# Two-layer model on one core: in the first mixer the normalised input is made by GpSimd and turned by a transposing DMA; in the second expert stage the last half-batches are finished by VectorE

### What does this kernel compute?

```
x = x + mixer0(ln_c(x))            # mLSTM: up-projection, 4-tap convolution, silu, decayed attention, down-projection
t = tokens(x); t = t + experts0(ln_t(t))
x = x + mixer1(ln_c(x))            # attention over tokens
t = tokens(x); t = t + experts1(ln_t(t))

ln_c(v) = (v - mean(v)) / sqrt(var(v) + 1e-6)      # over the 256 channels
mixer0:  up = xs @ W_up.T;  x_m, z = up[..., :512], up[..., 512:];  ... ; v from x_m by Wv; gates from q, k, v
experts: 2 of 8 experts by batch;  y = sum_e w_e * (gelu(xf @ W1_e + b1_e) @ W2_e + b2_e)
         out = layer_norm(y + x) * gamma + beta
```

### Which lines change?

For units 2 to 7 of mixer0, POOL writes `xn` (4 operations), ACT rounds it to f16 in one operation of 128x1024, POOL subtracts for the low part (2 operations), and SP issues one transposing DMA of 128x2048 f16 from the staging buffer `xs16` (the memory of `unr_last`) to `xn16`. Its two waits are on the low part and on the readers of `xn16` two units back. The 8 transposes, the 2 claims of a ring bank, the 2 rounding operations of ACT and the 2 subtractions of DVE go. Units 0 and 1 are prepared as before.

In the second expert stage (`out is not None`), half-batch 6 is normalised as half-batch 7 is: DVE centres its four tiles ahead of the last half-batch and scales one in each step of it, POOL keeps the root and one addition to X a tile, and ACT's four operations and POOL's eight by gamma and beta go. DVE makes the very last addition to X.

```diff
@@ -178,6 +178,8 @@
         uvar, uneg, ubias = (sb(n, [P, 2]) for n in ("uvar", "uneg", "ubias"))
         unr, acc = sb("unr", [P, 2, C]), sb("acc", [P, C])
         unr_last = sb("unr_last", [P, 4, C])
+        xs16 = unr_last[:, :, :].rearrange("p n c -> p (n c)").bitcast(F16).rearrange(
+            "p (a k j t) -> p a k j t", a=2, k=KC, j=TU)
         den, vsum, vroot = (sb(n, [P, 2 * NH]) for n in ("den", "vsum", "vroot"))
         gv32 = sb("gv32", [P, MC, 40])
 
...
@@ -203,6 +205,8 @@
         gate_n, ends_ready, heads_read = sem("gate_n"), sem("ends"), sem("heads_read")
         init_done, consts_hi = sem("init_done"), sem("consts_hi")
         ring_full = sem("ring_full")
+        x_low, xn_pool, xn_high = sem("x_low"), sem("xn_pool"), sem("xn_high")
+        xt_in = [sem(f"xt_in{i}") for i in range(2)]
         x_stats, x_rstd, xn_ready, xt_hi, xt_lo = (sem(n) for n in ("x_stats", "x_rstd", "xn", "xt_hi", "xt_lo"))
         conv_init, conv_done, xa_hi, xa_lo, sz_ready = (sem(n) for n in (
             "conv_init", "conv_done", "xa_hi", "xa_lo", "sz"))
...
@@ -338,6 +342,13 @@
                 load(slice(b * NT, (b + 1) * NT), x_in[b + 1])
             for b in range(B + 1):
                 sp.wait_ge(x_in[b], 16)
+            for u in range(2, NU):
+                sp.wait_ge(x_low, u - 1)
+                sp.wait_ge(v_ready, TU * (u - 1))
+                sp.dma_start_transpose(xn16[u % 2][:, :, :, :].rearrange("p a k (j t) -> p (a k j) t", t=P),
+                                       unr_last[:, :, :].rearrange("p n c -> p (n c)").bitcast(F16)).then_inc(xt_in[u % 2], 16)
+            for i in range(2):
+                sp.wait_ge(xt_in[i], 16 * (NU // 2 - 1))
 
         @block.tensor
         def _(pe):
...
@@ -361,8 +372,10 @@
                 o = claim("up", u, m)
                 if u == 0 and m == 0:
                     pe.wait_ge(wm_ready, 1)
-                if m == 0:
+                if m == 0 and u < 2:
                     pe.wait_ge(xt_lo, KC * u + KC)
+                elif m == 0:
+                    pe.wait_ge(xt_in[u % 2], 16 * (u // 2))
                 for k in range(KC):
                     t = product3(pe, o[:, :], [wup[:, a, k, m * P:(m + 1) * P] for a in (0, 1)],
                                  [xn16[u % 2][:, a, k, :] for a in (0, 1)], k == 0, k == KC - 1)
...
@@ -715,9 +728,6 @@
 
                 if on:
                     scores(g + 7)
-                if nxt2:
-                    turn_x(u + 2, 0)
-                    turn_x(u + 2, 1)
                 if on:
                     turn(2 * u, 0)
                     turn(2 * u, 1)
...
@@ -768,6 +778,13 @@
                 for j in range(TU) if u else range(TU // 2, TU):
                     act.activation(xn[:, j, :], X[:, TU * u + j, :], ACT.Identity, scale=rstd[:, j:j + 1],
                                    bias=xbias[:, j:j + 1]).then_inc(xn_ready, 1)
+
+            def high_split(u):
+                act.wait_ge(xn_pool, u - 1)
+                if u >= 3:
+                    act.wait_ge(xt_in[(u - 1) % 2], 16 * ((u - 1) // 2))
+                act.activation(xs16[:, 0, :, :, :], xn[:, :, :].rearrange("p j (k t) -> p k j t", k=KC),
+                               ACT.Identity).then_inc(xn_high, 1)
 
             def high_x(u, i):
                 act.wait_ge(ring_full, full("xt", u, i))
...
@@ -985,7 +1002,7 @@
                 if old:
                     high_h(2 * u - 1)
                 if nxt2:
-                    normalise(u + 2)
+                    high_split(u + 2)
                 if u == 0:
                     act.wait_ge(wd_in, 16)
                     act.activation(wdn[:, 0, :, :], s_wdn[:, :, :], ACT.Identity).then_inc(wd_hi, 1)
...
@@ -1009,9 +1026,6 @@
                 if old:
                     token_norm(2 * u - 2)
 
-                if nxt2:
-                    high_x(u + 2, 0)
-                    high_x(u + 2, 1)
                 if nxt:
                     read_values(k + 4)
                 if nxt2:
...
@@ -1042,11 +1056,27 @@
         def _(pool):
             def x_root(u):
                 pool.wait_ge(x_stats, u + 1)
-                if u >= 1:
+                if u in (1, 2):
                     pool.wait_ge(xn_ready, TU * u)
                 pool.tensor_tensor(rstd[:, :], lnv[:, :], K["neg_half"][:, 0:TU], ALU.pow)
                 pool.drain()
                 pool.tensor_tensor(xbias[:, :], xneg[:, :], rstd[:, :], ALU.mult).then_inc(x_rstd, 1)
+
+            def normalise(u):
+                if u == 2:
+                    pool.wait_ge(ring_full, full("xt", 1, KC - 1))
+                for j in range(TU):
+                    t = pool.tensor_scalar(xn[:, j, :], X[:, TU * u + j, :], rstd[:, j:j + 1], xbias[:, j:j + 1],
+                                           ALU.mult, ALU.add)
+                t.then_inc(xn_pool, 1)
+                pool.drain()
+
+            def low_x(u):
+                pool.wait_ge(xn_high, u - 1)
+                for k in range(KC):
+                    t = pool.tensor_tensor(xs16[:, 1, k, :, :], xn[:, :, k * P:(k + 1) * P], xs16[:, 0, k, :, :],
+                                           ALU.subtract)
+                t.then_inc(x_low, 1)
 
             def exp_args(u):
                 pool.wait_ge(m_ready, u + 1)
...
@@ -1168,6 +1198,8 @@
                     skip_part(2 * u)
                 if old:
                     token_root(2 * u - 2)
+                if nxt2:
+                    normalise(u + 2)
 
                 if on:
                     decayed_queries(k + 2)
...
@@ -1176,6 +1208,8 @@
 
                 if old:
                     low_h(2 * u - 1)
+                if nxt2:
+                    low_x(u + 2)
                 if on:
                     normed(2 * u)
 
...
@@ -1589,9 +1623,6 @@
                 if on:
                     take(g + 5)
                     weigh(g + 7)
-                if nxt2:
-                    low_x(u + 2, 0)
-                    low_x(u + 2, 1)
                 if on:
                     gate(2 * u)
                 if nxt2:
...
@@ -1814,7 +1845,10 @@
                              ).then_inc(w2_in[s], 16)
 
         def store(t, count):
-            sp.wait_ge(z_done, t + count)
+            if t < LAST * TH:
+                sp.wait_ge(z_done, t + count)
+            else:
+                sp.wait_ge(zl_done, t - LAST * TH + count)
             sp.dma_start(out[t * P:(t + count) * P, :].rearrange("(n p) c -> p n c", p=P),
                          X[:, t:t + count, :]).then_inc(x_out, 16)
 
...
@@ -1994,7 +2028,8 @@
         if front is not None:
             front.high_nf(0, 0)
             front.high_nf(0, 1)
-        normalise(LAST - 1)
+        if out is None:
+            normalise(LAST - 1)
         if front is not None:
             front.high_nf(0, 2)
             front.high_nf(0, 3)
...
@@ -2072,19 +2107,30 @@
             if layer == 0 and h == 6:
                 v_root_of(4)
                 v_root_of(5)
-        roots(LAST - 1)
-        tail(LAST - 1)
-        for n in range(TH):
+        def last_root(n):
             pool.wait_ge(y_stats, LAST + n + 1)
             pool.tensor_tensor(yrstd[:, 1, n:n + 1], yvar[:, 1, n:n + 1], K["neg_half"][:, 0:1],
                                ALU.pow).then_inc(y_rstd, 1)
-            if n >= 1:
-                pool.wait_ge(z_ready, tile(LAST, n))
-                pool.tensor_tensor(X[:, tile(LAST, n - 1), :], X[:, tile(LAST, n - 1), :], y[:, 1, n - 1, :],
-                                   ALU.add).then_inc(z_done, 1)
-        pool.wait_ge(z_ready, tile(LAST, TH))
-        pool.tensor_tensor(X[:, tile(LAST, TH - 1), :], X[:, tile(LAST, TH - 1), :], y[:, 1, TH - 1, :],
-                           ALU.add).then_inc(z_done, 1)
+
+        def finish(h, n, ready, done):
+
+            pool.wait_ge(*ready)
+            pool.tensor_tensor(X[:, tile(h, n), :], X[:, tile(h, n), :], y[:, h % 2, n, :], ALU.add).then_inc(done, 1)
+
+        roots(LAST - 1)
+        if out is None:
+            tail(LAST - 1)
+            for n in range(TH):
+                last_root(n)
+                if n >= 1:
+                    finish(LAST, n - 1, (z_ready, tile(LAST, n)), z_done)
+            finish(LAST, TH - 1, (z_ready, tile(LAST, TH)), z_done)
+        else:
+            for n in range(TH):
+                last_root(n)
+                finish(LAST - 1, n, (z_ready, tile(LAST - 1, n + 1)), z_done)
+                if n >= 1:
+                    finish(LAST, n - 1, (zl_ready, n), zl_done)
 
     def vector(dve, front=None):
         dve.wait_ge(router_in, 96)
...
@@ -2265,14 +2311,25 @@
                 v_scale()
                 front.low_weights()
 
+        def centred(h, n):
+            dve.scalar_tensor_tensor(out=y[:, h % 2, n, :], in0=y[:, h % 2, n, :], scalar=ymv[:, h % 2, n, 0:1],
+                                     in1=gam[:, :], op0=ALU.subtract, op1=ALU.mult)
+
+        def scaled(h, n, ready):
```

(28 more changed lines are left out.)

### What does the profiler show before the change?

The page is one execution under the profiler, slowest core; times in us unless marked ns, Lnnn a source line. Parts: engine busy times, 40 slices in busy tenths (PEclk is TensorE's granted clock), DMA queues, the critical chain, the costliest instruction groups (busy, mean ns, idle before and its releaser), DMA issues.

```text
span 1224.9 us, 24526 instructions
## 1 busy us (share of the span) xinstructions
PE 1103.1 (90%) x8868; PEld 797.0 (65%) x8868; DVE 895.6 (73%) x2184; ACT 756.2 (62%) x1488; POOL 725.8 (59%) x790
## 2 busy tenths in 40 slices
PE   5888988899898988998899999999989989899995
PEld 4566766767576766777566667666656567567664
DVE  5668878787778878777566765788888786666644
ACT  5666766768575766662666666474747552776661
POOL 2124555555455645667158897665666664378885
PEclk9898988899998999898899999999999999999998
DMA  9000000000000000000420200062515242223101
GB/s 299 1 1 2 2 1 1 2 2 1 2 1 2 2 1 2 2 1 1 139 92 30 91 2 1 5 117 51 105 35 105 52 93 62 97 78 113 36 18 52
DMA packets 98344, 52.05 MB, mean 42 GB/s; under 512 B 70884, under 2 KB 93544, under 8 KB 98000
## 3 DMA queue, kind: packets, MB, share of 16 engines
q1 hardware_dynamic: 97808, 49.89, 15.9%
q10 hardware_dynamic: 416, 0.59, 0.2%
HBM read 29.50 MB, written 4.19 MB: 28 GB/s over the span
## 4 chain that ended last, share of the span: by engine, by line
POOL 14%; PE 13%; issue 10%; POOLq 8%; DVE 3%; ACT 2%; DVEq 2%; SPq 0%; DMA 0%
PE ps L87 4%; PE ps L89 4%; PE ps L88 4%; POOLq L2618 2%; POOL y L2035 2%; POOL u L2054 2%; POOL y L2021 2%; POOL y L2018 2%; POOLq L2625 2%; POOL m_y L2626 2%; POOL X L2024 2%; POOLq L2056 1%; POOLq L2643 1%; POOL v_sm L2605 1%; POOLq L2010 1%
## 5 line engine op out<-in xcount | busy, mean ns | idle before, releaser
L87 PE MATMUL ps<-w,hp 128*128 128x256 f16 x768 | 210.2, 274 | 13.2 <-ACT m_y L2553 5.0
L88 PE MATMUL ps<-w,hp 128*128 128x256 f16 x768 | 210.1, 274 | 0.0
L89 PE MATMUL ps<-w,hp 128*128 128x256 f16 x768 | 210.1, 274 | 0.0
L2176 DVE TENSOR_TENSOR hp<-ps,hp 128x512 f16<-128x512 f32 x128 | 87.4, 688 | 81.6 <-ACT ps L1959 81.3
L1958 ACT ACTIVATE hp<-ps,b 128x512 f16<-128x512 f32 x128 | 89.0, 695 | 53.8 <-PE ps L89 52.3
L830 ACT ACTIVATE m_dbuf<-m_lw,m_cols 128x128 f32<-128x128 f32 x256 | 73.0, 375 | 55.4 <-PE m_lw L483 55.1
L87 PE MATMUL ps<-uf,w 128*128 128x512 f16 x256 | 97.1, 379 | 5.6 <-DVE uf L2151 3.1
L87 PEld LDWEIGHTS ps<-w,hp 128*128 128x128 f16 x768 | 75.4, 98 | 34.2 <-issue 6.9
L89 PE MATMUL ps<-uf,w 128*128 128x512 f16 x256 | 97.1, 379 | 0.0
L88 PE MATMUL ps<-uf,w 128*128 128x512 f16 x256 | 97.0, 379 | 0.0
L1066 POOL TENSOR_TENSOR m_xs<-m_xa,m_xs 128x512 f32<-128x512 f32 x28 | 36.0, 1286 | 86.1 <-ACT m_xs L839 84.7
(11 more groups left out here) (409 smaller groups left out, 3491.8 us busy)
## 6 DMA issues: line engine op xcount, KB each, us to landing
s<-in_e_w SPq DMA_DIRECT2D x30, 512.0 KB, 4.3
out<-X SPq DMA_DIRECT2D x7, 512.0 KB, 2.9
X<-in_x SPq DMA_DIRECT2D x3, 1024.0 KB, 11.3
sb<-in_e_b SPq DMA_DIRECT2D x16, 128.0 KB, 6.3
X<-in_x SPq DMA_DIRECT2D x2, 512.0 KB, 7.5
m_sz<-in_blocks SPq DMA_DIRECT2D x1, 1024.0 KB, 8.2
s<-in_e_w SPq DMA_DIRECT2D x8, 128.0 KB, 2.2
m_sel<-in_sel SPq DMA_DIRECT2D x1, 768.0 KB
```

The costliest lines, as they stand in the source:

```text
L87: pe.matmul(out, a[0], b[0], start=start, stop=False)
L88: pe.matmul(out, a[0], b[1], start=False, stop=False)
L89: return pe.matmul(out, a[1], b[0], start=False, stop=stop)
L2176: dve.tensor_tensor(hp[:, h % 2, 1, j, :], bank(i)[:, :], hp[:, h % 2, 0, j, :], ALU.subtract).then_inc(h_lo, 1)
```

### How fast was the old version?

| | |
|---|---|
| median of 3 runs | 1225.53 us (1219.67 to 1226.98) |
| profiled execution: time / span | 1226.68 us / 1224.9 us |
| busy: PE, PEld | 1103.1 us (90%), 797.0 us (65%) |
| busy: DVE, ACT, POOL | 895.6 (73%), 756.2 (62%), 725.8 (59%) |
| 200 to 270 us (in mixer0), of 70 us: PE, DVE, ACT, POOL | 63.83, 54.53, 46.08, 38.78 |
| granted TensorE clock, 200 to 270 us, and mean | 0.90, 0.962 |
| DMA share of 16 engines, 130 to 550 us | 0.00 to 0.01 |

### What happened to the run time?

Run time went down by 1.2%.

The changed kernel takes 1210.18 us (median of 4 runs, 1206.91 to 1212.64) against 1224.82 us before; the ratio is 0.9883, with a 95% interval of 0.9853 to 0.9914. It is faster by about 14 us. The profiled execution after has a span of 1210.8 us, before 1224.9 us.

What follows compares the result with a forecast made beforehand. The prediction took PE to pace the first mixer, with DVE close behind. From 1225.5 us it subtracted 5 us at the end of the span and 12 us in the mixer, giving 1208 us, between 1193 and 1227.

Steps and rivals of the forecast that it cites:

- 5 us at the end: End of the span: POOL no longer blocks the last tile's sum, DVE's chain grows near 0.5 us; 5 us less.
- 12 us in the first mixer: First mixer, six units: of 23 us off PE's own path, only half is expected to stay, 12 us.
- PE sets the pace, and its removed time is the gain, half of it kept.: First mixer: PE, busy 63.83 of 70 us, sets the pace; it loses 3.8 us a unit, half of 23 us stays.
- The wait is 1.86 us in each unit.: First mixer, six units: PE waited 1.86 us in each until DVE had freed a ring bank.
- ACT and DVE get lighter, by 2 and 1.4 us a unit.: First mixer, changed units: ACT gets lighter by some 2 us and DVE by 1.4 us a unit.
- POOL takes on four operations of 1.22 us.: First mixer, each unit: POOL's four new operations, 4.9 us, nearly fit in its 4.75 us idle ahead of the decayed queries.
- this low part in a gap of POOL: First mixer: POOL's low part fits in a gap later than its idle time ahead of the decayed queries.
- The transposing DMA has no row to price it.: First mixer: 0.5 MB transposed likely in under 10 us, startable at about 297 us, wanted by PE at about 307 us.
- the case that the transposes last 20 us and the kernel ends at 1268 us: First mixer: transposes take 20 us, not 10; PE stands 10 us longer in six units; chance of slower by over 1%: 0.11.
- a factor of one half: First mixer: only half of PE's 23 us stays, since DVE and the attention's scores, weights and sums are close behind PE.

### Why was the prediction right, and which of its steps were wrong?

The forecast was 1208 us, made of 5 us at the end of the span and 12 us in the first mixer; 1210.2 us were measured, and the traces show 3.3 and 10.7 us. The main cause of the gain is that the round trip by which the input used to be turned is gone from the first mixer: TensorE transposed into two PSUM banks, ScalarE rounded them, VectorE subtracted and freed them, and TensorE's next product waited for the first of these banks. Around it, from the product for the heads to the end of the first up-projection, six units took 65.3 us before and 54.5 us after. With the whole round trip put back on unused data, the rest of the change kept, the same stretch took 65.3 us, the mixer ended at 585.1 us, as before the change (584.8), instead of 574.1, and the kernel took 1224.6 us, ratio 1.0005 to the kernel before.

**"PE sets the pace, and its removed time is the gain, half of it kept." Wrong in its reason.** With eight transposes put back on PE in each of six units, 11 us of PE's time, the heads' product behind them came 2.4 us later than without. (The mixer's end came 1.3 us earlier, at 572.8 us, by luck: its last part, the same code in both, took 77.8 us at a granted clock of 0.97 instead of 81.5 us at 0.90.) The step took PE's 91% of busy time for the limit. Before the change PE reached the values 7.7 to 7.9 us behind the heads' product in each of the six units, at granted clocks from 0.57 to 0.79: with the clock at 0.57 it waited 0.3 us for the bank, at 0.79 it waited 1.8 or 1.9 us, and arrived at the same time. Both products start when VectorE has done something; without the round trip it takes 5.0 to 6.2 us, and PE doesn't wait there. PE's busy time even holds its own slack: in one unit after the change the granted clock stood at 0.50 between 299.0 and 301.5 us, that is at 1.2 GHz, behind a wait of 2.9 us for DVE.

**"The wait is 1.86 us in each unit." A real wait, over-sized.** The 1.86 us were read in one unit and counted six times, 11.2 us; the six waits were 0.65, 0.34, 0.79, 1.86, 0.72 and 1.83 us, 6.2 in all. With the transposes (1.6 to 2.0 us a unit, 11 us), 17 us left PE's path and not 23, and 11.2 us of them were saved between the heads' product and the values. Some 4 of the other 6 us went to the clock: the eight transposes of the attention's output there took 1.0 to 1.5 us a unit before and 1.5 to 2.0 after. The granted clock by windows in the unit from which the wait was read (us, busy of PE, PEld, DVE, ACT, POOL, clock, DMA share, GB/s), before and then after:

```profile
309.00:313.40 4.40, 4.40 (x13) 1.54 (x13) 2.11 (x5) 0.60 (x1) 4.08 (x4) 0.61 0.00 0
```

```profile
299.00:301.50 2.50, 2.50 (x23) 2.24 (x22) 2.27 (x6) 2.43 (x8) 2.50 (x3) 0.50 0.00 0
301.50:304.50 3.00, 3.00 (x14) 1.20 (x12) 2.35 (x6) 1.07 (x2) 2.84 (x3) 0.91 0.00 0
```

Before, the twelve products behind the wait of 1.86 us ran with 0.61 granted in this unit, most of them 0.43 us from one to the next instead of 0.22, and needed 4.4 us; after, with 0.91, 3.0 us. But it is this unit alone: behind the other five waits, one of them of 1.83 us, they took 2.8 us each. Over six units the twelve products took 18.3 us before and 18.7 after, so the clock behind the wait is no part of the gain.

**"ACT and DVE get lighter, by 2 and 1.4 us a unit." Right for ACT, not for DVE.** ACT's busy time up to the mixer's end fell by 11.7 us, DVE's grew by 2.3 us. DVE lost twelve subtractions, 8.2 us, and 7.8 us came back in its smallest operations: the divisor's, on 16 elements, stretched from 0.18 to 0.70 us while POOL subtracts the low part. The forecast placed this low part in a gap of POOL, which it had (it then waited 2.1 us more), but didn't ask what DVE does in the gap. That this is contention for SBUF between the two was told apart by two runs: a subtraction of 128x512 added to DVE took 0.68 us in all twelve cases with its first input in PSUM, and, with both inputs in SBUF, 0.68 us for the first and 2.39 us for the second of each unit, beside the same 128x1024 operation of POOL. The Trainium skill ("SBUF — State Buffer", section "Who interferes with whom") states it as a rule: a DVE instruction with two SBUF inputs contends with a GpSimd instruction that reads SBUF, and the port pair that they share is an exclusive lock, so that the second waits for the first. By that rule, the trace agrees: the first divisor operation starts at 285.77 us inside POOL's first subtraction (1.15 us long, from 285.25) and ends at 286.47. The new route as a whole, with this stretching in it, seems to cost some 4 us: with the round trip put back the heads' product behind the six units came at 507.3 us, and in the kernel before at 503.3 us. What the changed kernel would gain with the low part moved off the divisor was not tried.

**DVE's own 8 us were not the gain either.** With two 0.68 us subtractions a unit put back on DVE alone the mixer ended at 575.9 us, 1.8 us of the 10.7 (the times allow about half of it: ratio 0.9930 against 0.9883). By the traces PE's part and DVE's part alone cost 2.4 and 1.9 us at the heads' product behind the six units, and the whole round trip 14.7 us. ScalarE's two roundings alone were not put back; that they are the cause by themselves is not excluded by a run, though VectorE waits for them 0.2 us or less each time.

**"POOL takes on four operations of 1.22 us." Wrong size.** They took 0.56 us in the median (some were stretched, up to 2.03 us), as a multiplication and an addition; the row that priced them was a subtraction and a multiplication in the expert stage, of the same shape. It did no harm: in one unit in which they were stretched to 3.56 us together, POOL still waited 1.6 us for ACT behind them.

**"The transposing DMA has no row to price it." Wrong.** The kernel before issues 32 of them in the second mixer, in its own list of DMA issues, of the same size, 4.3 us from issue to landing in the median (4.2 to 6.1):

```profile
hp<-hp SPq DMA_TRANSPOSE x32, 4.3
```

The six new ones of 0.5 MB took the same (from the list after):

```profile
m_xn<-m_unr_last SPq DMA_TRANSPOSE x6, 4.3
```

The one issued at 290.0 us was needed at 303.1 us, some 9 us after its landing. With this row the case that the transposes last 20 us and the kernel ends at 1268 us would have had almost no chance. The Trainium skill ("DMA: Bandwidth & Descriptors", section "Latency and other measured facts") has 261 GB/s as the effective bandwidth of a DMA transpose, measured on one kernel; an estimate from it is 2 us for 0.5 MB. Here the trace shows less: the bytes moved at 199 to 222 GB/s and took 2.6 us, so 1.7 of the 4.3 us lie outside the transfer.

**"5 us at the end." Right in the mechanism; by the trace mis-sized.** The last tile is summed 0.1 us after PE's end, as forecast; the gap of 5.5 us is gone. The chain behind it grew by 1.8 us, where 0.5 were counted. Most of it (1.4 us) lies behind the last addition, and the missing term there is by the trace the stores: half-batch 6 can be stored only when its fourth tile is added, at 1205.3 us, and its 512 KB now travel together with the last tiles. The DMA slices from 1190 to 1211 us show the end of the kernel at 340 GB/s:

```profile
GB/s 0 0 0 0 0 0 0 0 0 0 0 16 0 16 0 0 0 0 0 0 0 0 0 0 0 0 0 0 0 0 0 273 341 349 338 341 338 18 0 0
```

The end came 4.1 us after the last addition, and 2.7 us before the change. No run stored the tiles in another order. With this stage changed alone the kernel took 1219.1 us, ratio 0.9948 (0.9926 to 0.9971), a gain of 3.5 to 9 us: this holds the forecast 5 us, and the 3 us of the trace lie just below it.

So the number came out by luck in part: the mixer's sum began with 23 us where 17 left PE's path, named the wrong engine as the pace, and was cut by a factor of one half that had been chosen for the attention's loop. Outside the stretch around the round trip, gains and losses cancelled (10.8 us inside it, 10.7 in the whole mixer), though PE's waits for DVE ahead of the heads grew from 17.6 to 22.9 us.

### What carries over to other kernels?

In a loop of four engines that are all 60 to 90% busy, price a removed step by the round trip that some engine waits for, not by the busy time it frees on the busiest engine: here 11 us of TensorE's work cost 2 to 3 us when put back alone, and the round trip around them at least 11 us. Read a wait in every unit before multiplying it: here it ranged from 0.3 to 1.9 us. Before work moves to GpSimd, look at what VectorE does in that stretch: short operations with both inputs in SBUF can be stretched fourfold (0.18 to 0.70 us here). At the end of a kernel, look at when the stores can leave; finishing the last tiles sooner bunches them. Whether it helps to store the earlier ones tile by tile was not tried.

### What did the runs show of the hardware?

- A VectorE subtraction of 128x512 took 679 to 681 ns with an input in PSUM and, beside the same GpSimd operation, 681 ns (the first) and 2391 ns (the second of each pair) with both inputs in SBUF.
- Eight f32 transposes of 128x128 added to TensorE in each of six units, 11 us of its time, moved the next unit's start by 2.4 us; at the low level of the granted clock (0.50) eight took 1.97 us.
- The same code, the last part of the first mixer, took 81.5 us at a granted clock of 0.90 and 77.8 us at 0.97.
- GpSimd's two-scalar operation on 128x256 f32 took 0.56 us as multiply and add, and 1.22 us as subtract and multiply. The rows differ also in how the tile is addressed, so which of the two it is stays open.
- A transposing DMA of 128x2048 f16 from SBUF to SBUF took 4.3 to 4.7 us from issue to landing, of which its bytes moved for 2.6 us at some 210 GB/s, while the DMA engines had almost nothing else to do.
